# Second attention of a gated cross-attention block: heads of a pair moved to two 64-row halves, maxima formed for two pairs at a time

## What was changed

The stack of 96 rows becomes two stacks of 48, one for each head of a pair: head 0 in rows 16 to 63, head 1 in rows 80 to 127. The rows of maxima are 12 for each half, in rows 0 to 11 and 64 to 75. As each half of the stack has its own head alone, the query operand of the maxima holds zeros where the other head's columns are, set once, and the DMA writes the queries between them; the masks, GpSimd's product and VectorE's copy into the second query operand go, and that copy is a DMA too. A unit of maxima is now two 64 x 64 matmuls, and units are formed two at a time: four matmuls into two banks of the ring, behind a wait for both. MAXIMA, which is still counted in units, has even numbers only. The keys arrive in 18 DMAs a batch instead of 9, of half as many rows each. VectorE's reduction takes all 128 rows of a unit instead of 112.

```diff
-SR, MR = 6 * 2 * HD, 3 * NPAIR
+MR, QROWS = 3 * NPAIR // 2, 16
+K_ROWS = ((QROWS, 3), (QROWS + 24, 2), (QROWS + 40, 1))
...
+    def rows_of(self, dma, b, i):
+        for r in range(2):
+            for row, n in K_ROWS:
+                at = 64 * r + row
+                dma(self.kst[b][at:at + HD * n, :, KT * i:KT * i + KT],
+                    self.kd[b, i][:, r, 0:n].rearrange("p c d k -> (c d) p k")).then_inc(self.s_kl[i], 16)
...
-    MAXIMA = (1, 1, 1, 4, 4, 3, 4, 3, 3, 0, 0, 0)
+    MAXIMA = (2, 0, 2, 4, 4, 2, 4, 4, 2, 0, 0, 0)
     BANKS = 3
-    PLACE = 3
...
-                    units[j].insert(PLACE, ("values", j - VALUES))
+                    others = sum(kind != "max" for kind, _ in units[j])
+                    units[j].insert(others + 2, ("values", j - VALUES))
...
+            def copy_queries(b, k, u, w):
+                if has(b, 1, B):
+                    sync.wait_ge(s_S, NCH * b)
+                sync.wait_ge(s_ql[w], 32 * (k + (1 + u)))
+                for r in range(2):
+                    rows = slice(64 * r + QROWS, 64 * r + 64)
+                    sync.dma_start(qst[w][rows, :], qmx[w][rows, 0:QW]).then_inc(s_qs, 16)
...
-                    elif kind == "max":
-                        i, p = idx // NPAIR, idx % NPAIR
...
-                        last = nc.tensor.matmul(R[:, 0:KT], qmx[w][:, PW * p:PW * p + P],
-                                                kst[w][0:SR, p, KT * i:KT * i + KT], start=True, stop=True)
...
+                def form_maxima(even, odd):
+                    even.free(pe)
+                    odd.free(pe)
+                    i, p = even.idx // NPAIR, even.idx % NPAIR
...
+                    pe.nop(nofuse=True)
+                    for n, unit in enumerate((even, odd)):
+                        for r in range(2):
+                            rows, at, cols = slice(64 * r, 64 * r + 64), 64 * (r ^ n), PW * (p + n) + T * r
+                            last = nc.tensor.matmul(unit.ps[at:at + 64, 0:KT], qmx[w][rows, cols:cols + 64],
+                                                    kst[w][rows, p + n, KT * i:KT * i + KT], start=True, stop=True)
+                        last.then_inc(s_full, 1)
...
-                            v.reduce_max(mx[:, i, p:p + 1], R[0:PW, 0:KT], axis=AX_X).then_inc(freed, 1)
+                            at = NPAIR // 2 * (p % 2) + p // 2
+                            v.reduce_max(mx[:, i, at:at + 1], R[:, 0:KT], axis=AX_X).then_inc(freed, 1)
...
-                    if j == 6 and has(b, -1, B - 2):
...
-                        v.tensor_copy(qst[w][0:SR, :], qmx[w][:, 0:QW]).then_inc(s_qs, 1)
...
-                nc.gpsimd.tensor_tensor(qmx[u][:, 0:QW], qraw[u][:].rearrange("q p r t -> q (p r t)"), qmask[:], ALU.mult
-                                        ).then_inc(s_qm, 1)
```

More of the change, by code:

```diff
@@ L440, in __init__ @@
         self.nc, self.d = nc, d
-        self.kd = nc.dram_tensor("k_parts", (2, NTH, NPAIR, 3, 2, HD, KT), BF16, kind="Internal").ap()
-        self.kst = [sp.sb(f"kst{u}", [SR + MR, NPAIR, S], BF16) for u in range(2)]
+        self.kd = nc.dram_tensor("k_parts", (2, NTH, NPAIR, 2, 3, HD, KT), BF16, kind="Internal").ap()
+        self.kst = [sp.sb(f"kst{u}", [P, NPAIR, S], BF16) for u in range(2)]
         self.s_kw, self.s_kl = [sp.sem(f"kw{i}") for i in range(NTH)], [sp.sem(f"kl{i}") for i in range(NTH)]
@@ L518, in store @@
             for c in range(3):
-                sync.dma_start(self.kd[b, i, :, c], self.parts[:, n, c, :]).then_inc(self.s_kw[i], 16)
+                sync.dma_start(self.kd[b, i, :, :, c], self.parts[:, n, c, :]).then_inc(self.s_kw[i], 16)
         for i in range(NTH):
             sync.wait_ge(self.s_kw[i], 96)
+    def rows_of(self, dma, b, i):
[4 more added lines that the diff above has]
+                    self.kd[b, i][:, r, 0:n].rearrange("p c d k -> (c d) p k")).then_inc(self.s_kl[i], 16)
     def stack(self, sync):
@@ L527, in stack @@
                 if b:
[L528 to L532, removed]
+                    sync.wait_ge(self.s_kl[i], 96)
+                self.rows_of(sync.dma_start, b, i)
 def assign(nc, phase, tokens, rowmask, psL, experts_n, bias, scale, take, put, weight, table, dest, d,
@@ L1026, in attention @@
     PW, QW = 2 * T, H * T
-    MAXIMA = (1, 1, 1, 4, 4, 3, 4, 3, 3, 0, 0, 0)
+    MAXIMA = (2, 0, 2, 4, 4, 2, 4, 4, 2, 0, 0, 0)
     BANKS = 3
-    PLACE = 3
     VALUES = 2
     VW = 2 * HD + 1
-    qd = nc.dram_tensor("q_parts", (NPAIR, 6, 2, HD, NT * P), BF16, kind="Internal").ap()
+    qd = nc.dram_tensor("q_parts", (NPAIR, 2, 6, HD, NT * P), BF16, kind="Internal").ap()
     kd, kst = early.kd, early.kst
@@ L1040, in attention @@
         sel, own = sp.sb("sel", [P, 2, P]), sp.sb("own", [P, 2, P])
-        qmask = sp.sb("qmask", [SR, QW], BF16)
         own_pair = sp.sb("own_pair", [P, QW])
@@ L1050, in attention @@
         q32, qrest = sp.sb("q32", [P, NT * P]), sp.sb("qrest", [P, NT * P - 512])
-        qparts, mask32 = sp.sb("qparts", [P, 3, NT * P], BF16), sp.sb("mask32", [SR, QW])
-        s_mask, s_wq, s_wk, s_w, s_q, s_q32, s_B, s_qp, s_dve, s_bqs, s_one, s_ones, s_fill, s_warm = (
-            sp.sem(n) for n in ("mask", "wq", "wk", "w", "q", "q32", "B", "qp", "dve", "bqs", "one", "ones",
+        qparts = sp.sb("qparts", [P, 3, NT * P], BF16)
+        s_wq, s_wk, s_w, s_q, s_q32, s_B, s_qp, s_dve, s_bqs, s_one, s_ones, s_fill, s_warm = (
+            sp.sem(n) for n in ("wq", "wk", "w", "q", "q32", "B", "qp", "dve", "bqs", "one", "ones",
                                 "fill", "warm"))
@@ L1056, in attention @@
         QUERIES = (slice(0, 512), slice(512, NT * P))
-        loads = ((mask32, "pair_mask"), (wvT, "L1_W_vT"), (bvc, "L1_b_v"),
+        loads = ((wvT, "L1_W_vT"), (bvc, "L1_b_v"),
                  (wo_plain, "L1_W_oT_plain"), (bo, "L1_b_o"), (own_pair, "pair_rows"), (woT, "L1_W_oT"),
@@ L1063, in attention @@
         krest = sp.sb("krest", [P, NTH, KT])
[L1064 to L1068, removed]
+        qmx = [sp.sb(f"qmx{u}", [P, QW + 64 - T], BF16) for u in range(2)]
+        qst = [sp.sb(f"qst{u}", [P, QW], BF16) for u in range(2)]
+        mx, nmx, mrest = (sp.sb("mx", [P, NTH, NPAIR]), sp.sb("nmx", [P, 2, NPAIR // 2]),
+                          sp.sb("mrest", [P, 2, NPAIR // 2]))
+        mparts = sp.sb("mparts", [P, 2, 3, NPAIR // 2], BF16)
         sums = sp.sb("sums", [P, 2, 2, T])
@@ L1078, in attention @@
         s_free = [sp.sem(f"free{r}") for r in range(BANKS)]
-        s_full, s_qm, s_qs, s_mp, s_S, s_exp, s_PV, s_ou, s_rc, s_dm, s_set = (
-            sp.sem(n) for n in ("full", "qm", "qs", "mp", "S", "exp", "PV", "ou", "rc", "dm", "set"))
+        s_full, s_qs, s_mp, s_S, s_exp, s_PV, s_ou, s_rc, s_dm, s_set = (
+            sp.sem(n) for n in ("full", "qs", "mp", "S", "exp", "PV", "ou", "rc", "dm", "set"))
         def ring(b):
@@ L1173, in fill_ones @@
             def fill_ones():
-                sync.wait_ge(s_one, 1)
+                sync.wait_ge(s_one, 2)
                 for u in range(2):
-                    rest = kst[u][SR:SR + MR, 1 - u:NPAIR, :]
-                    sync.dma_start(rest, kst[0][SR:SR + MR, 0:1, :].broadcast_to([MR, NPAIR - 1 + u, S])
-                                   ).then_inc(s_ones, 16)
+                    for row in (0, 64):
+                        rest = kst[u][row:row + 16, 1 - u:NPAIR, :]
+                        sync.dma_start(rest, kst[0][row:row + 16, 0:1, :].broadcast_to([16, NPAIR - 1 + u, S])
+                                       ).then_inc(s_ones, 16)
             def load_queries(b, u):
                 if has(b, 0, B):
-                    sync.wait_ge(s_qm, b + 1)
+                    sync.wait_ge(s_qs, 32 * (b + 1))
+                    sync.wait_ge(s_mp, b + 1)
                 for r in range(2):
-                    src = qd.rearrange("p c r d t -> (c r d) p t")[:, :, bass.ds((b + 2) * TP, T)]
-                    sync.dma_start(qraw[u][:, :, r, :], src).then_inc(s_ql[u], 16)
+                    dst = qmx[u][64 * r + QROWS:64 * r + 64, 0:QW].rearrange("q (p r t) -> q p r t", p=NPAIR, r=2)
+                    src = qd[:, r].rearrange("p c d t -> (c d) p t")[:, :, bass.ds((b + 2) * TP, T)]
+                    sync.dma_start(dst[:, :, r, :], src).then_inc(s_ql[u], 16)
+            def copy_queries(b, k, u, w):
[5 more added lines that the diff above has]
+                    sync.dma_start(qst[w][rows, :], qmx[w][rows, 0:QW]).then_inc(s_qs, 16)
             def body(k, u):
@@ L1195, in store @@
                     for c in range(3):
-                        sync.dma_start(kd[u, i, :, c], kparts[:, i, c, :]).then_inc(s_kw[i], 16)
+                        sync.dma_start(kd[u, i, :, :, c], kparts[:, i, c, :]).then_inc(s_kw[i], 16)
+                if has(b, -1, B - 2):
+                    copy_queries(b, k, u, w)
                 if has(b, 0, B - 3):
                     for i in range(NTH):
-                        sync.wait_ge(s_kl[i], 48 * (b + 1))
```

(101 more changed lines are left out.)

4 lines of the change are left out of this document (removed).

## The program it belongs to

```python
def _L1_xattn_ref(query_modal, key_value_modal, Wq, bq, Wk, bk, Wv, bv, Wo, bo):
    NUM_HEADS, HEAD_DIM = 16, 8
    q = _split_heads(query_modal @ Wq.T + bq)        # 32 x 16 x 56 x 8
    k = _split_heads(key_value_modal @ Wk.T + bk)    # 32 x 16 x 1500 x 8
    v = _split_heads(key_value_modal @ Wv.T + bv)
    scores = jnp.einsum('bhnd,bhmd->bhnm', q, k) * HEAD_DIM ** (-0.5)
    attn = jax.nn.softmax(scores, axis=-1)
    x = jnp.einsum('bhnm,bhmd->bhnd', attn, v)
    return x.transpose(0, 2, 1, 3).reshape(query_modal.shape) @ Wo.T + bo
x = x + jnp.tanh(g_xattn[1]) * _L1_xattn_ref(_layernorm(x), ctx_1024, ...)
```

## Where the time went without the edit

| | before |
|---|---|
| median of three runs | 1537.39 us |
| profiled execution: time / span | 1538.19 us / 1536.4 us |
| PE busy | 1226.3 us (80%) |
| DVE busy | 974.5 us (63%) |
| ACT busy | 629.9 us (41%) |
| POOL busy | 433.6 us (28%) |
| from 990 to 1041 us: PE / DVE / ACT / POOL busy | 48.58 / 39.76 / 29.20 / 15.26 us |
| the same stretch: granted TensorE clock, DMA share | 1.00, 0.84 |

### Profiler output for the unedited kernel

The page is one execution under the profiler, slowest core; times in us unless marked ns, Lnnn a source line. Parts: engine busy times, 40 slices in busy tenths (PEclk is TensorE's granted clock), DMA queues, the critical chain, the costliest instruction groups (busy, mean ns, idle before and its releaser), DMA issues. The chain is left out here.

```text
span 1536.4 us, 37802 instructions
## 1 busy us (share of the span) xinstructions
PE 1226.3 (80%) x13724; PEld 783.1 (51%) x13725; DVE 974.5 (63%) x2220; ACT 629.9 (41%) x1023; POOL 433.6 (28%) x375
## 2 busy tenths in 40 slices
PE   3888886269258969999999999999999999944873
PEld 1555564147224545555555555555555555633652
DVE  3445655312467757778787887878878788575333
ACT  2111113124214535555555555555555555631331
POOL 0000003447212422242332423324233242003662
PEclk9899996589658989999999999999999999956997
DMA  4689864775256887787878778787787778121113
GB/s 120 199 259 292 266 198 140 167 159 155 74 139 172 178 209 150 156 162 151 171 159 163 160 148 171 159 165 158 150 171 162 163 157 161 24 67 48 40 38 91
DMA packets 276829, 233.20 MB, mean 152 GB/s; under 512 B 65409, under 2 KB 261769, under 8 KB 276652
## 3 DMA queue, kind: packets, MB, share of 16 engines
q1 hardware_dynamic: 271484, 222.20, 63.1%
q0 software_dynamic: 4480, 8.01, 2.0%
q10 hardware_dynamic: 816, 2.36, 0.4%
HBM read 180.80 MB, written 51.81 MB: 151 GB/s over the span
## 5 line engine op out<-in xcount | busy, mean ns | idle before, releaser
L1458 DVE TENSOR_REDUCE at_mx<-at_psR 112x1 f32<-112x500 f32 x768 | 481.1, 671 | 44.2 <-PE at_psR L1279 21.9
L1379 ACT ACTIVATE at_prob<-at_psS 128x896 f32<-128x896 f32 (+1 forms) x384 | 352.0, 917 | 177.6 <-PE at_psS L1319 173.6
L1279 PE MATMUL at_psR<-all_kst,at_qmx 96*128 96x500 bf16 x768 | 265.1, 389 | 24.4 <-POOL at_qmx L1531 8.3
L1319 PE MATMUL at_psS<-at_qst,all_kst 120*128 120x112 bf16 (+1 forms) x3072 | 218.0, 214 | 8.5 <-DVE at_qst L1473 7.9
L1337 PE MATMUL at_psO<-at_prob,at_val 128*17 128x112 f32 x6144 | 222.6, 263 | 0.6 <-ACT at_prob L1379 0.5
L1319 PEld LDWEIGHTS at_psS<-at_qst,all_kst 120*128 120x128 bf16 (+1 forms) x3072 | 180.9, 100 | 58.7 <-issue 31.3
L1520 POOL TENSOR_TENSOR at_kparts<-at_krest,at_zeros 128x500 bf16<-128x500 f32 x90 | 111.9, 1244 | 323.0 <-DVE at_krest L1451 323.0
L1337 PEld LDWEIGHTS at_psO<-at_prob,at_val 128*17 128x17 f32 x6144 | 124.8, 97 | 125.0 <-issue 106.8
L1395 ACT COPY at_val<-at_psR 128x256 f32<-128x256 f32 (+2 forms) x224 | 73.2, 342 | 229.3 <-PE at_psR L1287 229.3
L1287 PE MATMUL at_psR<-at_wvT,at_ctxT 128*128 128x128 f32 (+1 forms) x768 | 124.5, 285 | 16.9 <-DVE at_mx L1458 15.8
L1287 PEld LDWEIGHTS at_psR<-at_wvT,at_ctxT 128*128 128x128 f32 (+1 forms) x768 | 101.7, 191 | 66.4 <-DVE at_mx L1458 63.0
(11 more groups left out here) (264 smaller groups left out, 1486.3 us busy)
## 6 DMA issues: line engine op xcount, KB each, us to landing
all_kst<-k_parts SPq DMA_DIRECT2D x96, 375.0 KB, 6.6
k_parts<-at_kparts SPq DMA_DIRECT2D x270, 125.0 KB
va_side<-in_ctx SPq DMA_DIRECT2D x32, 768.0 KB, 7.3
va_ctxT<-in_ctxT SPq DMA_DIRECT2D x16, 1500.0 KB
all_kst<-k_parts SPq DMA_DIRECT2D x96, 250.0 KB, 7.5
at_ctxT<-in_ctxT SPq DMA_DIRECT2D x32, 750.0 KB, 4.9
all_kst<-k_parts SPq DMA_DIRECT2D x96, 125.0 KB, 8.2
ff_w<-in_L_w SPq DMA_DIRECT2D x32, 256.0 KB, 2.8
```

What stands on the lines that cost most here:

```text
L1279: last = nc.tensor.matmul(R[:, 0:KT], qmx[w][:, PW * p:PW * p + P], kst[w][0:SR, p, KT * i:KT * i + KT], start=True, stop=True)
L1319: last = nc.tensor.matmul(psS[0:n, j % 2, p // 4, PW * (p % 4):PW * (p % 4) + PW], kst[u][:, p, P * j:P * j + n], qst[u][:, PW * p:PW * p ...
L1379: nc.scalar.activation(prob[j % 2][0:n, :].rearrange("p (a q) -> p a q", a=2), psS[0:n, j % 2, :, 0:QW // 2], ACT.Exp).then_inc(s_exp, 1)
L1458: v.reduce_max(mx[:, i, p:p + 1], R[0:PW, 0:KT], axis=AX_X).then_inc(freed, 1)
```

## Timing with the edit

New time over old: 1.0549, so slower.

The changed kernel took 1625.01 us (median of 4 runs, 1622.0 to 1628.63) where the kernel before took 1539.74 us (1532.1 to 1544.33) on the same chip: a ratio of 1.0549, 95% interval 1.0514 to 1.0584. It is 85 us slower. The profiled executions have spans of 1621.4 and 1536.4 us.

The account below looks back on a forecast made before the run. VectorE's reductions were taken to set the pace. Per batch 2.75 - 0.8 - 0.49 + 0.4 = 1.9 us, 60 us in 32, lowered to 52 us slower, gave 1589 us, range 1530 to 1622 us.

Parts of the forecast that it names:

- the joint wait: Maxima's matmuls: a pair takes two of three banks, so the second pair waits for both reductions and VectorE idles.
- TensorE's saving: Maxima's matmuls on TensorE: at best 2.5 us a batch saved, mostly beside the path that VectorE's reductions set.
- Length and number of the gaps: VectorE idle before second pairs: some 0.5 us, five to six times a batch, 2.5 to 3 us against 0.8 now.
- Changes of array mode and the split transposition: Going between whole-array and quarter-array matmuls, and the maxima's transposition in parts: perhaps 0.4 us a batch added.
- The copy of 0.49 us taken from VectorE: VectorE's copy into the second query operand goes: 0.49 us a batch saved, all that VectorE loses.
- The sum, 1.9 us a batch: Whole batch: gaps added, old gaps and copy subtracted, 0.4 us added: 1.9 us slower, 60 us in 32 batches.
- gaps that would overlap with waits for exp: In the batches: some new VectorE gaps coincide with waits for exp, so 52 us is taken instead of 60.
- GpSimd's product and the smaller query packets: GpSimd's product and the query DMA's packets: not waited for, so given no term in the sum.

Follow-up runs that it names:

- the order alone: Kernel before with the even distribution of maxima (2,0,2,4,4,2,4,4,2) and the values' new place, units single, each with its own wait: 1545.69 us, ratio 1.0026.
- the split of its wait with the order kept: Changed kernel with the second unit of a pair waiting for its own bank just ahead of its own matmuls: 1591.82 us, 1.0351 to the kernel before.

## Review

### Why the prediction was right in kind and too low in size

The main cause is the joint wait: the changed kernel forms the maxima's matmuls for two units at a time, and so waits until two of the ring's three PSUM banks are free. The forecast said so: a second pair in a step can start only when both reductions of the first are over, VectorE idles meanwhile, and since VectorE sets the pace the time goes up. Put into the kernel before with nothing else but the order that it needs, the pairing took 1609.7 us against 1536.2 (ratio 1.0473), and the order without the joint wait 1545.7 us (1.0026). VectorE's idle time ahead of the reductions, between 600 and 1300 us, rose from 12.0 to 75.2 us in the changed kernel.

- Slower, in the forecast 1589 us, measured 1625.0 us, 3 us above the range's upper end. The direction and the mechanism held. The forecast was 52 us above the kernel before; the profiled runs differ by 85, of which 71.9 us lie in the batches and 13.4 in the entry of the stage.
- TensorE's saving lies beside the path: right. The matmuls of the maxima kept TensorE busy for 106 us less (265.1 to 159.1 us) and the kernel lost 85 us. The Trainium skill, TensorEngine Tiling (Array Packing), section PSUM Bottleneck, says that tiling speeds up TensorE but not the emptying of PSUM, which may then be the limit; the trace agrees, with reductions of 671 ns before and 673 ns after.
- Length and number of the gaps, some 2 us a batch more than before: about right, partly by luck. With the joint wait added to the order alone, the median batch grew from 27.79 to 29.86 us. In the one batch of the changed kernel read gap by gap there were more gaps than forecast, seven instead of five to six, six of them of 0.54 to 0.58 us and one of 0.38, 3.74 us in all against 0.77 before; but between the gaps the reductions followed each other faster (0.62 us each instead of 0.65), which the forecast did not have. The order has no term in the forecast and took 0.36 us of the median batch.
- Changes of array mode and the split transposition, 0.4 us: not measured by themselves. An estimate: the median batch of the changed kernel is 0.24 us shorter than that of the kernel before with the pairing alone (29.62 against 29.86), although VectorE's copy of 0.49 us is gone, so that some 0.25 us are left for them. The Trainium skill, TensorEngine Tiling (Array Packing), section Key Properties, says that a change of tiling mode drains TensorE; no run here shows the drain apart from the rest. Without pairing the quartered array costs more: the median batch took 28.42 us with single 64 x 64 units and 27.52 over the whole array, and VectorE's waits for the maxima, between 600 and 1300 us, were 43.9 and 5.8 us.
- The copy of 0.49 us taken from VectorE: counted rightly. No such copy is left in the changed kernel's batch.
- The sum, 1.9 us a batch: the median batch grew by 2.2 us (27.43 to 29.62). All 31 grew by 71.9 us, 2.3 each; 6.8 us of that fall in a single batch, in which TensorE waits 17.1 us instead of 10.5 for the context's DMA. The forecast had taken its 60 us for the batches down to 52, for gaps that would overlap with waits for exp. That step fails: the pairing alone, in the old layout, made the 31 batches 70.8 us longer.
- GpSimd's product and the smaller query packets were said not to be waited for, and the forecast has no term at all for the entry of the stage, that is up to the first write of the maxima under the queries. This is the largest single step that fails: the entry grew by 13.4 us, and without them the time would have lain inside the range. In the page before, the row of the maxima's matmuls names a wait of 8.3 us for that very product, once, at the start; taking it out did not shorten the entry. Since the 64-row contraction of the maxima reads the rows of ones too, those are needed before the first maxima and not, as before, before the first scores. Their four DMAs were issued ahead of loads for which TensorE then waited 15 us; put behind them, they made it wait 17.6 us for the queries, and the time stayed at 1624.2 us. That they are the whole of the entry's loss is not shown, as no run did without them.
- The rows and the DMAs were given no cost. They have one: with single matmuls over the whole array in the old order, the new layout alone took 1582.1 us (1.0313), 14 us of it in the entry and 23 us in the batches by the profiled runs. Of the latter, 20.8 us are TensorE's longer waits for the context's DMA, 35.6 us instead of 14.8. That the more numerous key DMAs on the same queue cause them was not tried by itself.

The costs do not add up as separate terms. Pairing costs 4.7% when it is put into the kernel before, layout, DMAs and single 64 x 64 units 4.05%, and all together 5.5%, so some 3.3%, or 50 us, are lost whichever of the two is there. In the paired kernel the context's DMA is waited for 17.6 us, no longer 35.6, and the batches of both paired kernels last the same in sum (933.7 and 934.9 us). Taken out of the changed kernel, the pairing gives back 29 us (1595.7 us), the split of its wait with the order kept 33 us (1591.8 us, as TensorE reached the second pair late), and the layout with the quartered array 15 us (1609.7 us). So the pairing is the larger cause in either direction, but taking it away does not by itself bring the old time back.

### What to carry to other kernels

Before several units of a ring are formed at once, set the units taken together against the ring: where a group takes two of three banks and the next group has to wait for both, the reader that sets the pace stands idle for one full round trip per group (here 0.55 us, 2.4 to 3 us a batch). A faster producer was worth nothing here: TensorE was busy 106 us less on these matmuls. A shorter round trip or a further bank might be; no run tried either. And when an operand gets a new first reader, follow its preparation to the start of the stage as well: what was ready in time for the old one may hold up the new one.

### What was not expected of the hardware

- Four 64 x 64 matmuls of 500 columns, two by two on the same rows with different moving operands, took 0.41 us from the first start to the last end, where a single 96 x 128 one took 0.38 to 0.39 us and two 0.58 to 0.60 (ends of matmuls are modelled in the profile). By these rows they ran side by side almost in full.
- The four DMAs that spread 16 rows of ones over the key tiles kept the queues busy at a low rate. In this view of the changed kernel's DMA from 428 to 485 us (40 slices, busy tenths and GB/s) the sixth to fourteenth slice, at 8 or 9 tenths, moved 93 to 158 GB/s, and the next four, at 9, 305 to 377:

```profile
DMA  0169998999999999998415200000000000098999
GB/s 0 47 117 333 227 93 131 122 158 114 120 131 95 102 347 358 377 305 343 62 33 116 33 0 0 0 0 0 0 0 0 0 11 0 11 121 338 405 403 410
```
